# A three-block decoder layer on one core: new instruction orders with TensorE's 64-column work grouped, context parts made from a transposed load, v projected in 128 columns

## The chip, the cores and the metric

The kernel runs on one core of one Trainium2 chip. The metric is the device time of one execution in microseconds (us), as the median of several runs. The trace shows one profiled execution; times inside it count from the start of its span.

## What is computed

The input is x of shape 32 x 64 x 256 (2,048 tokens) and a context of shape 32 x 64 x 64. Three blocks follow one another, each as `x = layernorm(x + block(x))`:

```
x = layernorm(x + attn(x))        # 16 heads of 16, ternary weights, int8 per-token activations, rope
x = layernorm(x + xattn(x, ctx))  # 32 query heads of 8 on 8 key heads; k = v = ctx
x = layernorm(x + ffn(x))         # 8 experts, top 2 by sigmoid gate, plus one shared expert, silu
```

Attention goes over the 64 tokens of a sequence. In the reference's bitlinear, x is rounded per token to 127 steps of its largest magnitude g, and multiplied with ternary weights.

## The kernel before

The 2,048 tokens are 16 tiles of 128 tokens (two sequences each). A tile goes through stage A (self-attention), stage B (cross-attention) and stage C (the feed-forward block, in five pieces of columns: piece 0 the shared expert and the gate, pieces 1 to 4 two experts each).

The program is written out per engine. Each engine has a function `turn(i, t0, t1, ...)`, a hand-written list of steps in which the steps of different tiles stand interleaved (t0 the newest tile, t4 or t5 the oldest); a loop calls it once per tile. Each engine runs its list strictly in order, and steps on different engines meet through semaphores. So one turn of TensorE's list is the period of the whole kernel once the pipe is full, and the order inside a turn decides who waits. Steps marked `if i == n` are the set-up (weight rounding, splitting of the feed-forward weights into a high and a low part, scales), put into the first turns.

What the change and the steps of the prediction touch:

- TensorE writes two kinds of output. Most matmuls fill 128 output columns of the array (`128*128` in the rows). `stack_k`, `stack_q` (L1336, L1343), `scores_a` (L1355), `attend_a` (L1384), `stack_context` (L1417), `stack_x1` (L1427), `scores_b` (L1440), `attend_b` (L1472) and `project_v` (L1323) fill 64 columns (`128*64`), in pairs for the two halves.
- The context of a tile must lie stacked as high part, low part and high part again along the partitions (`cs`). GpSimd makes these parts once for all tiles (`normalise_context`, `context_high`, `context_low`, L1150 to L1163), TensorE transposes them per tile (`stack_context`), and VectorE copies the result out of PSUM (`copy_context`, L565).
- `project_v` computes v in four pieces of 64 output columns, so that both sequences lie where `v_heads` on ScalarE wants them; that takes scales that are spread to the other half by a small matmul (`spread_gv`, L1280).
- `selectors` (L1136, L1137) on GpSimd builds two constant matrices; `exponents_a` and `exponents_b` use them to subtract each row's maximum.
- x is loaded in two parts, `HEAD_TILES = 4` tiles first, so that tile 0 can begin before the rest has come. The peak of each token (L376) and the scales follow from it.
- The chain from stage A to stage B of one tile: `project_out` on TensorE (L1402), `residual_a` (L557) and statistics on VectorE, `rstd` on GpSimd (L1173 to L1178), `norm_a` and `norm_a_high` on ScalarE (L863), `x1_low` on GpSimd (L1195), then `stack_x1` on TensorE.

Of the kernel before, what the change touches and what calls it, by code (L numbers as in the profile page):

```python
# [9 lines left out]
BF16 = mybir.dt.bfloat16  # L10
ALU = mybir.AluOpType
# [24 lines left out]
HEAD_TILES = 4  # L36
C_IDENT = 0
C_SELA = C_IDENT + P
C_SELB = C_SELA + SH
C_DUP = C_SELB + 2 * XP  # L40
C_COS = C_DUP + P
C_SIN = C_COS + SD
C_MASKA = C_SIN + SD
C_HALF = C_MASKA + 2
C_RANK = C_HALF + 2
# [3 lines left out]
def constants():  # L49

    c = np.zeros((P, C_END), np.float32)
    c[:, C_IDENT:C_IDENT + P] = np.eye(P)
    col = np.arange(P)
    for part in range(2):
        c[part * SH:(part + 1) * SH, C_SELA:C_SELB] = -np.eye(SH)
        c[part * 2 * XP:(part + 1) * 2 * XP, C_SELB:C_DUP] = -np.eye(2 * XP)
    for b in range(2):
        c[b * SEQ + col % SEQ, C_DUP + col] = 1.0
        c[b * SEQ:(b + 1) * SEQ, C_HALF + b] = 1.0
# [4 lines left out]
    for h in range(2):  # L64
        c[:, C_MASKA + h] = (col % 32) // SD == h
# [4 lines left out]
def decoder_layer(nc, x, ctx, ctx_v, wq, wk, wv, wo, gate, w1, w2, w3, ws1, ws2, ws3, const, out):  # L70
    ntiles = x.shape[1]
    with ExitStack() as stack:
# [26 lines left out]
        selA = sb("selA", [P, SP_ * P], BF16)  # L99
        selB = sb("selB", [P, XP * P], BF16)  # L100
        dup = cst[:, C_DUP:C_DUP + P]
# [4 lines left out]
        wsum = sb("wsum", [P, 4])  # L106
# [7 lines left out]
        o_c = sb("o_c", [P, 1])  # L114
# [23 lines left out]
        gv = sb("gv", [P, 2, ntiles])  # L138
        gvd = sb("gvd", [P, 2, ntiles])
# [25 lines left out]
        c_parts = sb("c_parts", [P, ntiles, 8 * CPITCH], F16)  # L165
# [13 lines left out]
        gate_s = sb("gate_s", [P, 3, NE])  # L179
# [5 lines left out]
        cs = sb("cs", [P, 2, 2, 4, SEQ], F16)  # L185
# [5 lines left out]
        with ExitStack() as early:  # L191
# [41 lines left out]
        rsA_ready, att_ready, quant2, o_scale = sig("rsA_ready"), sig("att_ready"), sig("quant2", 4), sig("o_scale")  # L233
# [100 lines left out]
        def _(dve):  # L334
# [345 lines left out]
            def turn(i, t0, t1, t2, t3, t4, t5):  # L680
# [5 lines left out]
                if t4 is not None:  # L686
                    gated(t4, 1)
# [982 lines left out]
```

## Time and profile before

| | us |
|---|---|
| median of 3 runs (437.83 to 438.36) | 437.89 |
| the profiled execution, its own time | 438.52 |
| its span, first to last instruction | 436.6 |
| TensorE matmul busy | 390.7 (89%) |
| VectorE busy | 352.9 (81%) |
| ScalarE busy | 275.3 (63%) |
| GpSimd busy | 165.4 (38%) |

A busy time is the union of the engine's instructions; the share alone does not tell which engine sets the end, since the start and the tail of the pipe have other limits than its middle.

### The profile page before, as it was taken

How to read it: one execution, taken by the hardware profiler on the slowest of the kernel's cores; microseconds unless marked ns; L12 is line 12 of the kernel's file. 1: busy time of each engine (PE TensorE's matmuls, PEld its weight loads, DVE VectorE, ACT ScalarE, POOL GpSimd, SP SyncE). 2: the span in 40 equal slices, each digit the busy share in tenths (PEclk: the TensorE clock that was granted, in tenths of full speed). 3: DMA queues.
4: the chain of work that ended last, by engine and by line, in shares of the span. 5: the costliest groups of instructions: out<-in, count | busy, mean ns of one | idle time of the engine just before them, and what ended most of it. 6: DMA issues, size and time to landing. Idle time of an engine off the chain costs nothing.

```text
span 436.6 us, 14374 instructions
## 1 busy us (share of the span) xinstructions
PE 390.7 (89%) x5599; PEld 324.7 (74%) x5614; DVE 352.9 (81%) x1020; ACT 275.3 (63%) x654; POOL 165.4 (38%) x324
## 2 busy tenths in 40 slices
PE   0363869999999999999999999999999999999984
PEld 0252657788888888888888888888888888887863
DVE  4997775888888888978888888888888989877653
ACT  1236664767676776768586857676767768565532
POOL 7527643541614252433434341615242513222211
PEclk9999995799999999999999999999999999999998
DMA  8930000000000000000000000000000000000000
GB/s 275 376 137 0 2 2 2 2 4 2 2 16 2 14 4 14 2 16 3 2 15 2 15 2 15 2 14 4 14 2 14 4 14 3 14 3 14 2 12 25
DMA packets 6914, 11.58 MB, mean 27 GB/s; under 512 B 832, under 2 KB 5696, under 8 KB 6464
## 3 DMA queue, kind: packets, MB, share of 16 engines
q1 hardware_dynamic: 6848, 10.67, 6.9%
q8 instruction: 44, 0.72, 0.7%
q14 instruction: 22, 0.18, 0.1%
HBM read 8.57 MB, written 2.10 MB: 24 GB/s over the span
## 4 chain that ended last, share of the span: by engine, by line
PE 81%; DVE 2%; POOL 1%; ACT 1%; issue 1%; POOLq 0%; DVEq 0%
PE UP L1501 25%; PE ACC L1523 13%; PE PB L1472 8%; PE TR L1509 5%; PE PB L1440 4%; PE PA L1384 3%; PE PB L1457 3%; PE PB L1459 3%; PE PA L1371 2%; PE PB L1417 2%; PE PA L1355 2%; PE PB L1427 2%; PE PA L1373 2%; PE PA L1336 2%; PE PA L1343 2%; PE TR L1485 1%
## 5 line engine op out<-in xcount | busy, mean ns | idle before, releaser
L1010 ACT ACTIVATE th<-UP,gate_s 128x128 f32<-128x128 f32 x128 | 40.1, 366 | 40.2 <-PE UP L1501 40.2
L1186 POOL TENSOR_TENSOR rope<-rope_c,rope_s 128x256 f32<-128x256 f32 x16 | 13.9, 870 | 114.7 <-DVE rope_s L490 114.7
L1501 PE MATMUL UP<-w13h,xTh 128*128 128x512 f32 (+1 forms) x160 | 54.6, 423 | 0.9 <-DVE xTl L597 0.9
L569 DVE TENSOR_REDUCE mB<-PB 128x8 f32<-128x512 f32 x64 | 43.5, 691 | 11.2 <-PE PB L1440 11.0
L969 ACT ACTIVATE probsB<-PB,b_scale 128x512 f32<-128x512 f32 x64 | 44.0, 693 | 8.3 <-PE PB L1459 8.3
L1523 PE MATMUL ACC<-w2h,hTh 128*128 128x256 f32 x144 | 47.5, 330 | 0.9 <-DVE hTl L670 0.9
L1501 PE MATMUL UP<-w13l,xTh 128*128 128x512 f32 (+1 forms) x160 | 46.6, 373 | 0.0
L1501 PE MATMUL UP<-w13h,xTl 128*128 128x512 f32 (+1 forms) x160 | 46.6, 373 | 0.0
L1523 PE MATMUL ACC<-w2h,hTl 128*128 128x256 f32 x144 | 40.2, 279 | 0.0
L1523 PE MATMUL ACC<-w2l,hTh 128*128 128x256 f32 x144 | 40.2, 279 | 0.0
L645 DVE SCALAR_TENSOR_TENSOR ug<-th,UP 128x256 f32<-128x256 f32 (+1 forms) x80 | 31.1, 389 | 10.9 <-ACT th L1010 9.5
L670 DVE TENSOR_TENSOR hTl<-TR,hTh 128x256 fp32r<-128x256 f32 (+1 forms) x80 | 31.5, 394 | 9.4 <-ACT hTh L1021 9.4
L662 DVE SCALAR_TENSOR_TENSOR hh<-UP,gate_s,ug 128x128 f32<-128x128 f32 x128 | 38.1, 339 | 0.2
L1021 ACT CAST hTh<-TR 128x256 fp32r<-128x256 f32 (+1 forms) x80 | 28.1, 351 | 15.5 <-PE TR L1509 13.5
L1472 PE MATMUL PB<-vB,probsB 128*64 128x18 f32 x1024 | 36.4, 214 | 0.0
L1457 PE MATMUL PB<-mTB,selB 128*128 128x128 bf16 x256 | 34.6, 221 | 1.0 <-ACT probsB L969 0.5
L1472 PEld LDWEIGHTS PB<-vB,probsB 128*64 128x64 f32 x1024 | 33.3, 140 | 2.8
L1459 PE MATMUL PB<-xs,cs 128*128 128x64 f16 x512 | 34.4, 193 | 0.0
L1501 PEld LDWEIGHTS UP<-w13h,xTl 128*128 128x128 f32 x160 | 29.3, 190 | 6.1
L1501 PEld LDWEIGHTS UP<-w13l,xTh 128*128 128x128 f32 x160 | 29.2, 190 | 5.5
L1202 POOL TENSOR_TENSOR resB<-attB,x 128x256 f32<-128x256 f32 x16 | 11.8, 735 | 56.2 <-DVE attB L591 56.2
L930 ACT ACTIVATE probsA<-PA,a_scale 128x512 f32<-128x512 f32 x32 | 22.0, 687 | 15.2 <-PE PA L1373 14.1
(175 smaller groups left out, 1089.4 us busy)
## 6 DMA issues: line engine op xcount, KB each, us to landing
w<-w SPq DMA_DIRECT2D x4, 512.0 KB, 10.1
out<-y SPq DMA_DIRECT2D x16, 128.0 KB, 1.7
x_all<-x SPq DMA_DIRECT2D x1, 1536.0 KB, 9.6
vB<-ctx_v SPq DMA_DIRECT2D x1, 1152.0 KB, 12.0
w2f<-w SPq DMA_DIRECT2D x1, 1024.0 KB, 6.8
x_all<-x SPq DMA_DIRECT2D x1, 512.0 KB, 6.0
c_all<-ctx SPq DMA_DIRECT2D x1, 512.0 KB, 10.4
watt<-wq SPq DMA_DIRECT2D x1, 256.0 KB, 2.7
```

The costliest lines, as they stand in the source:

```text
L569: V.tensor_reduce(mB[:, k * 8:k * 8 + 8], heads(PB[k % 2][:], SEQ), axis=AX.X, op=ALU.max).then_inc(mB_done, 1)
L645: V.scalar_tensor_tensor(out=ug[:, k, 0:w], in0=th[:, k, 0:w], scalar=1.0, in1=UP[k][:, 0:w], op0=ALU.add, op1=ALU.mult).then_inc(u_ready, 1)
L662: last = V.scalar_tensor_tensor(out=hh[:, k, e * P:(e + 1) * P], in0=UP[k][:, w + e * P:w + (e + 1) * P], scalar=gate_s[:, 2, ex:ex + 1], ...
L670: V.tensor_tensor(hTl[:, k, 0:w], TR[:, 0:w], hTh[:, k, 0:w].bitcast(F32), ALU.subtract).then_inc(hTl_ready, 1)
L969: S.activation(probsB[:, 4 * k:4 * k + 4].rearrange("p h t -> p (h t)"), PB[k % 2][:], ACT.Exp, scale=b_scale[:, t:t + 1]).then_inc(probsB ...
L1010: last = S.activation(th[:, k, e * P:(e + 1) * P], UP[k][:, e * P:(e + 1) * P], ACT.Tanh, scale=gate_s[:, 1, ex:ex + 1] if n else 0.5)
L1021: S.copy(hTh[:, k, 0:w], TR[:, 0:w]).then_inc(hTh_ready, 1)
L1457: T.matmul(PB[n % 2][:, first:first + P], selB[:, hp * P:(hp + 1) * P], mTB[:], start=True, stop=False)
L1459: last = T.matmul(PB[n % 2][:, first + b * SEQ:first + (b + 1) * SEQ], cs[:, c, b, 2 * half:2 * half + 2].rearrange("p h t -> p (h t)"), x ...
L1472: last = T.matmul(PB[0][b * SEQ:(b + 1) * SEQ, first:first + 2 * (XD + 1)], probsB[:, hp, b * SEQ:(b + 1) * SEQ], vB[:, t, b, hp // 8 * 2 ...
L1501: last = T.matmul(UP[m % 2][:, 0:w_], a[:, t % 2, k], (w13h, w13l)[w][:, k, first:first + w_], start=(n == 0), stop=(n == 5))
L1523: last = T.matmul(ACC[:, 0:HID], a[:, m % 2, e * P:(e + 1) * P], w[:, ex], start=(m == 0 and n == 0), stop=(m == NB - 1 and e == 1 and n = ...
```

## The change

- All five engines get new orders. On TensorE the 64-column steps stand together: `attend_b` with `stack_k` and `stack_q`, `stack_x1` between the two halves of `scores_a`, `scores_b` with `attend_a`.
- `stack_context` and `copy_context` go. The context is loaded a second time, transposed and into four groups of 32 partitions (four DMAs of 512 KB). Per tile, three small GpSimd operations make the parts (`context_parts`) and four VectorE operations spread them over the heads (`spread_context`), into a double-buffered `cs`.
- `project_v` becomes two matmuls of 256 columns in the 128-column kind; the scale spreading (`spread_gv`, `v_scales_copy`) goes, with one scale per token instead.
- The selector matrices come by DMA (786 KB). The ones in `vB` come with its load.
- `HEAD_TILES` is 2. In the first turns the order of the set-up is another: the weight sums and rounding of wq and wk go ahead of the peaks of x.
- Smaller: one step less in the rounding of the attention's output (`att_scale`), one instruction instead of two in `gate_powers`, and the high part of the maxima by a maximum of a value with itself instead of a copy.

```diff
-HEAD_TILES = 4
+HEAD_TILES = 2
...
+            sp.dma_start(select[:], sel).then_inc(ld_sel, 16)
+            for slot in range(4):
+                sp.dma_start(cT[slot * 32:(slot + 1) * 32].rearrange("p t n -> p (t n)"), ctx_t).then_inc(ld_ctxt, 16)
...
-            def copy_context(t):
-                dve.wait_ge(cs_ps, at(t, cs_ps, 1))
-                if t > 0:
-                    dve.wait_ge(eB_ps, at(t, eB_ps, 0))
-                V.tensor_copy(cs[:].rearrange("p c b h t -> p (c b h t)"), PB[1][:].bitcast(F16)).then_inc(cs_ready, 1)
+            def spread_context(t):
+
+                dve.wait_ge(c_ready, at(t, c_ready, 1))
+                if t > 1:
+                    dve.wait_ge(eB_ps, at(t - 1, eB_ps, 0))
+                for h in range(4):
+                    last = V.tensor_scalar(cs[:, t % 2, :, :, h], c_part[:].rearrange("p (c b t) -> p c b t", c=2, b=2),
+                                           cst[:, C_MASKB + h:C_MASKB + h + 1], None, ALU.mult)
+                last.then_inc(cs_ready, 1)
...
-                V.tensor_scalar(gate_s[:, 1], gate_s[:, 0], 0.5, None, ALU.mult)
-                V.tensor_tensor(gate_s[:, 2], gate_s[:, 0], gate_s[:, 0], ALU.mult).then_inc(sh_ready, 1)
+                V.scalar_tensor_tensor(out=gate_s[:, 1], in0=gate_s[:, 0], scalar=4.0, in1=gate_s[:, 0],
+                                       op0=ALU.mult, op1=ALU.mult).then_inc(sh_ready, 1)
...
-            def selectors():
-                pool.wait_ge(ld_cst, 16)
-                G.tensor_copy(heads(selA[:], SEQ), each(cst[:, C_SELA:C_SELB], SH, SEQ))
-                G.tensor_copy(heads(selB[:], SEQ), each(cst[:, C_SELB:C_DUP], 2 * XP, SEQ)).then_inc(select_ready, 1)
...
+                G.tensor_scalar(cn[:], cT[:, t], inv, None, ALU.mult).then_inc(c_scaled, 1)
+                pool.wait_ge(c_scaled, at(t, c_scaled, 1))
+                G.tensor_tensor(c_hi[:], cn[:], cst[:, C_LOW:C_LOW + 1].broadcast_to([P, HID]), ALU.mult).then_inc(c_half, 1)
+                pool.wait_ge(c_half, at(t, c_half, 1))
+                G.tensor_tensor(c_part[:], cn[:], c_hi[:], ALU.subtract).then_inc(c_ready, 1)
...
-                for b in range(2):
-                    for h in range(2):
-                        for k in range(KC):
-                            last = T.matmul(PA[1][h * SEQ:(h + 1) * SEQ, b * P:(b + 1) * P], xqT[:, k, b * SEQ:(b + 1) * SEQ],
-                                            wv_t[:, k].rearrange("p (h two d) -> p h two d", two=2, d=SD)[:, :, h],
-                                            start=(k == 0), stop=(k == KC - 1))
+                for k in range(KC):
+                    last = T.matmul(PA[1][:, 0:HID], xqT[:, k], wv_t[:, k], start=(k == 0), stop=(k == KC - 1))
```

The first place is TensorE in a full turn, before. A row gives the line, the operation, output<-inputs and the columns of output by columns streamed; x16 is how many in a row. L1472 is `attend_b`, L1336 and L1343 stack k and q, L1523 a piece of the feed-forward's second matmul, L1509 a transpose for it, L1355 `scores_a`.

```order
L1472 MATMUL PB<-vB,probsB 64x18 x16
L1336 MATMUL PA<-ident,qk_parts 64x128 x16
L1343 MATMUL PA<-ident,qk_parts 64x128 x16
L1523 MATMUL ACC<-w2h,hTh 128x256
L1523 MATMUL ACC<-w2h,hTl 128x256
L1523 MATMUL ACC<-w2l,hTh 128x256
L1472 MATMUL PB<-vB,probsB 64x18 x16
L1509 MATMUL TR<-cst,hh 128x128 x2
L1355 MATMUL PA<-ks,qs 64x128 x16
L1501 MATMUL UP<-w13h,xTh 128x512 x2
```

Behind it the same place of the changed kernel (L1415 is now `attend_b`, L1294 and L1301 the stacking, L1452 the transpose, L1444 the feed-forward's first matmul, L1313 `scores_a`, L1370 `stack_x1`).

```order
L1415 MATMUL PB<-vB,probsB 64x18 x16
L1294 MATMUL PA<-ident,qk_parts 64x128 x16
L1415 MATMUL PB<-vB,probsB 64x18 x16
L1301 MATMUL PA<-ident,qk_parts 64x128 x16
L1452 MATMUL TR<-cst,hh 128x128 x2
L1444 MATMUL UP<-w13h,xTh 128x512 x2
L1444 MATMUL UP<-w13h,xTl 128x512 x2
L1444 MATMUL UP<-w13l,xTh 128x512 x2
L1313 MATMUL PA<-ks,qs 64x128 x8
L1370 MATMUL PB<-ident,x_parts 64x128 x16
L1313 MATMUL PA<-ks,qs 64x128 x8
```

The stretches of 64 columns were cut by one of 128 columns before and after the second `attend_b`; now all four steps are one stretch, and `stack_x1` stands between the halves of `scores_a`. Over a whole turn there were nine stretches of 64 columns before (one of them `project_v`), and there are four now, so 18 changes of kind per turn become 8.

The second place is VectorE in a full turn, where the context's copy stood before (L565, between pieces of the feed-forward: L645 `gated`, L662 `times_up`).

```order
L480 BN_AGGR stB<-stB 128x2
L662 SCALAR_TENSOR_TENSOR hh<-UP,gate_s,ug 128x128 x2
L645 SCALAR_TENSOR_TENSOR ug<-th,UP 128x256
L565 COPY cs<-PB 128x1024
L662 SCALAR_TENSOR_TENSOR hh<-UP,gate_s,ug 128x128 x2
L670 TENSOR_TENSOR hTl<-TR,hTh 128x256
```

In the changed kernel the four spreading operations (L566) come behind both residuals, just after the statistics of stage A that GpSimd waits for.

```order
L634 SCALAR_TENSOR_TENSOR gate_s<-rt 128x8
L556 SCALAR_TENSOR_TENSOR resA<-TR,ga,x_all 128x256
L640 SCALAR_TENSOR_TENSOR gate_s<-gate_s 128x8
L478 BN_STATS stA<-resA 128x6
L483 BN_AGGR stA<-stA 128x2
L680 SCALAR_TENSOR_TENSOR resC<-ACC,x 128x256
L566 TENSOR_SCALAR cs<-c_part,cst 128x4x64 x4
L648 SCALAR_TENSOR_TENSOR ug<-th,UP 128x256
```

So one reading of PSUM became four operations from SBUF to SBUF, at another place.

The third place is VectorE's first work, before: the peaks of four tiles ahead of the weights.

```order
L343 TENSOR_REDUCE wabs<-watt 128x1 x2
L376 TENSOR_REDUCE peak<-x_all 128x4
L382 TENSOR_SCALAR peak<-peak 128x4
L384 RECIPROCAL q_inv<-peak 128x4
L386 TENSOR_SCALAR q_inv<-q_inv 128x4
L350 TENSOR_SCALAR wscale<-ACC 128x2
L352 RECIPROCAL winv<-wscale 128x2
L363 TENSOR_SCALAR wround<-watt,winv 128x512
```

And after: the rounding of wq and wk first, then the peaks of two tiles.

```order
L354 TENSOR_REDUCE wabs<-watt 128x1 x2
L361 TENSOR_SCALAR wscale<-ACC 128x2
L363 RECIPROCAL winv<-wscale 128x2
L373 TENSOR_SCALAR wround<-watt,winv 128x512
L376 TENSOR_SCALAR wround<-wround 128x512
L380 TENSOR_TENSOR score_c<-wscale 128x1
L382 TENSOR_SCALAR score_c<-score_c 128x1
L386 TENSOR_REDUCE peak<-x_all 128x2
```

The weights' work moved into the time before x is there.

## Rows read from the trace of the kernel before

**Rows 1.** The page: TensorE's granted clock in 40 slices, and GB/s moved.
```profile
PEclk9999995799999999999999999999999999999998
...
GB/s 275 376 137 0 2 2 2 2 4 2 2 16 2 14 4 14 2 16 3 2 15 2 15 2 15 2 14 4 14 2 14 4 14 3 14 3 14 2 12 25
```

**Rows 2.** Busy time by stretch: length, each engine, granted clock, DMA share, GB/s.
```profile
63.50:86.73 23.23, 21.62 (x274) 17.66 (x277) 15.57 (x43) 12.88 (x29) 10.87 (x17) 0.63 0.01 2
86.73:110.02 23.29, 23.22 (x352) 19.42 (x354) 20.06 (x62) 15.99 (x40) 7.61 (x16) 1.00 0.01 2
366.17:388.18 22.01, 22.01 (x341) 18.86 (x342) 18.04 (x60) 14.47 (x36) 5.33 (x16) 1.00 0.02 8
406.70:436.60 29.90, 21.32 (x179) 17.98 (x179) 16.05 (x54) 10.55 (x31) 5.37 (x17) 0.93 0.04 14
```

**Rows 3.** Timeline of TensorE in a full turn: start, duration, line, operation.
```profile
203.10 1.11 PE L1472 MATMUL PB<-vB,probsB 128*64 128x18 f32 x32
204.05 0.62 PE L1336 MATMUL PA<-ident,qk_parts 128*64 128x128 f16 x16
204.50 0.62 PE L1343 MATMUL PA<-ident,qk_parts 128*64 128x128 f16 x16
205.05 0.39 PE L1523 MATMUL ACC<-w2h,hTh 128*128 128x256 f32 x1
...
205.60 1.11 PE L1472 MATMUL PB<-vB,probsB 128*64 128x18 f32 x32
206.64 0.44 PE L1509 MATMUL TR<-cst,hh 128*128 128x128 f32 x2
...
210.78 0.64 PE L1417 MATMUL PB<-ident,c_parts 128*64 128x128 f16 x16
211.25 0.61 PE L1427 MATMUL PB<-ident,x_parts 128*64 128x128 f16 x16
```

**Rows 4.** VectorE groups of the whole run: count, busy, mean ns.
```profile
L565 DVE COPY cs<-PB 128x1024 f16<-128x1024 f16 x16 | 11.0, 685 | 0.0
L591 DVE TENSOR_TENSOR attB<-PB,rsB 128x256 f32<-128x256 f32 x16 | 6.8, 424 | 0.6
```

**Rows 5.** Timeline of GpSimd and VectorE around 223 us.
```profile
222.83 0.73 POOL L1187 TENSOR_TENSOR rope<-rope_c,rope_s 128x256 f32<-128x256 f32 x1
...
222.93 0.66 DVE L637 TENSOR_SCALAR gate_s<-gate_s 128x8 f32<-128x8 f32 x1
223.50 0.15 DVE L638 TENSOR_TENSOR gate_s<-gate_s 128x8 f32<-128x8 f32 x1
```

**Rows 6.** Timeline of the start: all engines.
```profile
7.63 1.22 DVE L376 TENSOR_REDUCE peak<-x_all 128x4 f32<-128x1024 f32 x1 [2.81 <-DMA x_all<-x]
...
12.57 2.00 DVE L366 TENSOR_SCALAR wround<-wround 128x512 f32<-128x512 f32 x1
...
31.03 1.88 DVE L438 TENSOR_SCALAR a_scale<-peak_all,score_c 128x12 f32<-128x12 f32 x1
...
49.39 2.02 DVE L457 TENSOR_SCALAR gv<-peak,cst,v_c 128x12 f32<-128x12 f32 x2
...
12.15 2.14 POOL L1137 CAST selB<-cst 128x2048 bf16<-128x2048 f32 x1
...
30.98 1.90 POOL L1150 TENSOR_TENSOR c_all<-c_all,peak_inv 128x1024 f32<-128x1024 f32 x1 [7.01 <-DVE peak_inv L431]
...
24.03 1.07 PE L1336 MATMUL PA<-ident,qk_parts 128*64 128x128 f16 x16 [4.63 <-POOL qk_parts L1191]
...
63.50 0.72 PE L1336 MATMUL PA<-ident,qk_parts 128*64 128x128 f16 x16 [1.93 <-POOL qk_parts L1191]
...
36.05 1.14 ACT L855 CAST w13h<-w 128x1156 fp32r<-128x1156 f32 x1
```

**Rows 7.** Timeline of VectorE and GpSimd: the chain from stage A to stage B.
```profile
224.62 0.47 DVE L557 SCALAR_TENSOR_TENSOR resA<-TR,ga,x_all 128x256 f32<-128x256 f32 x1
...
208.35 0.68 POOL L1195 TENSOR_TENSOR x_parts<-x,x_parts 128x256 f16<-128x256 f32 x1
```

More of the change, by code:

```diff
@@ L64, in constants, with selectors, decoder_layer @@
     for h in range(2):
-        c[:, C_MASKA + h] = (col % 32) // SD == h
+        c[:, C_MASKA + h] = (row % 32) // SD == h
+    for h in range(4):
+        c[:, C_MASKB + h] = (row % 32) // XD == h
+    c[:, C_LOW] = (row // 32 == 1) | (row // 32 == 2)
     c[:, C_RANK:C_END] = (NE - np.arange(NE)) / (2.0 * NE)
     return c
-def decoder_layer(nc, x, ctx, ctx_v, wq, wk, wv, wo, gate, w1, w2, w3, ws1, ws2, ws3, const, out):
+def selectors():
+    s = np.zeros((P, (SP_ + XP) * P), np.uint16)
+    minus_one = np.uint16(0xBF80)
+    for part in range(2):
+        for head in range(SH):
+            s[part * SH + head, head * SEQ:(head + 1) * SEQ] = minus_one
+        for head in range(2 * XP):
+            first = SP_ * P + head * SEQ
+            s[part * 2 * XP + head, first:first + SEQ] = minus_one
+    return s
+def decoder_layer(nc, x, ctx, ctx_t, ctx_v, sel, wq, wk, wv, wo, gate, w1, w2, w3, ws1, ws2, ws3, const, out):
     ntiles = x.shape[1]
@@ L455, in v_scales @@
                 tiles = part_tiles(part)
[L456 to L464 removed]
+                V.tensor_scalar(v_scale[:, tiles], peak[:, tiles], v_c[:, 0:1], None, ALU.mult).then_inc(gv_ready, 1)
             def low_part_w13(n):
@@ new lines, in turn @@
+                if i == 6:
+                    low_part_w13(2)
+                if i == 5:
+                    v_scales(1)
+                if i == 2:
+                    weight_sums(3)
+                if t3 is not None:
+                    gate_select(t3)
+                if i == 0:
+                    weight_sums(1)
+                if i == 5:
+                    low_part_w13(0)
+                if t1 is not None:
+                    residual_a(t1)
+                if t3 is not None:
+                    gate_powers(t3)
@@ L788, in turn @@
+                if t1 is not None:
+                    sums(t1, stA, resA, resA_ready, bnA)
+                if i == 4:
+                    peaks_tiles(2)
+                if t1 is not None:
+                    mean_variance(t1, stA, bnA, varA_ready)
+                if t4 is not None:
+                    residual_c(t4)
                 if i == 1:
                     ternary(1)
-                if t0 is not None:
-                    rope_part(t0, 0)
+                if t1 is not None:
+                    spread_context(t1)
@@ L839, in _ @@
+                if t2 is not None:
+                    denominators_b(t2)
+                if i == 2:
+                    weight_scales(1)
+            run(dve, turn, 4, 5)
         @block.scalar
@@ L1618, in turn @@
                     exponents_b(t2, 1)
+                if t1 is not None:
+                    transpose_xq2(t1, reader((hTl_ready, t4, 5), (xTl_ready, t3, 1), (xqT_ready, t0, 1), (resA_ready, t2, 1)))
+                if t4 is not None:
+                    down(t4, 4)
+                if t2 is not None:
+                    exponents_b(t2, 2)
+                if t1 is not None:
+                    project_out(t1)
                 if i == 1:
                     gather_peaks(0)
-            run(pe, turn, 3, 6)
+                if t3 is not None:
+                    up(t3, 2)
+                if t2 is not None:
+                    exponents_b(t2, 3)
+            run(pe, turn, 4, 6)
 def kernel(x, ctx_512, L0_attn_w_q, L0_attn_w_k, L0_attn_w_v, L0_attn_w_o, L0_ffn_gate_w, L0_ffn_w1, L0_ffn_w2,
```

562 lines of the change are left out of this document (228 added, 334 removed).

## Prediction

> **What bounds the kernel now.** I read first the busy time by stretches, because the page's 89% for TensorE is a mean over a start, a full pipe and a tail. Once the pipe is full, a turn takes 23.29 us and TensorE is busy for 23.22 us of it, at the full clock [rows 2]. Twelve such turns stand one after another, from 86.73 to 366.17 us (279.44 / 12 = 23.29). There TensorE is the bound, without a gap worth naming; VectorE is next with 20.06 us, ScalarE has 15.99 and GpSimd 7.61. So in this middle, 64% of the span, a microsecond of TensorE's work that goes is a microsecond per turn, until VectorE stops it.
>
> The start is of another kind. TensorE first stacks k of tile 0 at 24.03 us and of tile 2 at 63.50, each time after waiting for GpSimd's part of q and k [rows 6]: the latency of stage A's chain and of the set-up on VectorE count there, not TensorE's work. From 63.50 to 86.73 TensorE is busy for 21.62 us, but its granted clock is 0.63 on average [rows 2], and the clock line shows the dip [rows 1]: it fell from the 2.4 to the 1.2 GHz level about where TensorE had waited at 63.50. That stretch is TensorE's work too, at a low clock. The tail, from 366.17, is 70.4 us: one more full turn of 22.01 us, then ever fewer tiles, in which one tile's own latency counts.
>
> **TensorE's turn, part by part.** The timeline of a full turn gives what a step takes, start to start [rows 3]. `stack_context` takes 211.25 - 210.78 = 0.47 us, and it is gone: -0.47. Grouping: the same `attend_b` half takes 204.05 - 203.10 = 0.95 us when another 64-column step follows, and 206.64 - 205.60 = 1.04 us when a 128-column one follows. Stacking k, followed by its like, takes 0.45 us; stacking q, followed by a 128-column matmul, 0.55. So a change of kind costs 0.09 to 0.10 us. I take 0.085, as I have not read both directions everywhere. The new order has 8 changes per turn for 18: 10 x 0.085 = -0.85. `project_v` streams as much as before (eight matmuls of 128 columns two abreast, now two of 256), so it counts as nothing beyond its two changes of kind, which are among the ten. Sum: -1.32, taken as -1.3 us. The turn becomes 22.0 us. With the higher price for a change it would be 21.8, with none 22.8.
>
> **VectorE's turn.** It loses the copy, 0.69 us [rows 4], about 0.15 for `att_scale` (as small as L638 in [rows 5]), and the slow instruction in `gate_powers`: L637 took 0.66 us for 8 elements, and its neighbour L638 0.15 [rows 5]. L637 began while GpSimd's L1187 ran and ended 0.03 us after it, so some 0.5 us were a wait. The new single instruction I count at 0.15, the wait saved. Added are four operations of 256 16-bit elements, SBUF to SBUF. No row has these. Below, they cost a quarter of the copy's 0.69, that is 0.17 each; above, what 256 elements of 32 bits cost, 0.42 (L591) [rows 4]. I take 0.25, nearer to the copy, as it too moves 16-bit elements. So 20.06 - 0.69 - 0.15 - 0.66 + 4 x 0.25 = 19.6 us, and 19.2 to 20.2 with the bounds. That is below 22.0, so VectorE isn't the bound by its work. If its cover in TensorE's turn went, each of these would show in full; with 2.4 us left it is covered, unless waits come on top (a rival below).
>
> **GpSimd's turn.** Three operations of 256 elements per tile, about 0.7 each by L1187 and L1195 (0.73, 0.68) [rows 5, 7]: +2.1 on 7.61 us. Hidden by its idle time, except where `quantise`, `add_rope` and `qk_low`, which are queued behind `context_parts`, become late. `context_parts` has a tile of lead over its reader, and `cs` has two buffers; the wait for `c_ready` on VectorE should have long been satisfied. I count nothing.
>
> **The start.** Four rows show what goes [rows 6]. (a) VectorE waited 2.81 us for x to come at 7.63 and then reduced four tiles in 1.22; the weights' rounding now fills that wait, and two tiles take about 0.6. (b) Rounding took 2.00 us at 12.57 while GpSimd built a selector (12.15 for 2.14 us); without that it costs what is left of it beyond some 0.5, as the selectors come by DMA: -1.5. Together (a) and (b) are worth 2.5 to 4 us, and I take 3. (c) L438 took 1.88 us at 31.03, beside GpSimd's L1150 of 1.90 over the whole context. The latter is now 256 elements, 0.7 us: -1.2. (d) The two scale operations of L457 at 49.39 took 2.02 us, and they are now one small one, at an earlier place: -1.8. All four lie on VectorE's way to the next rope, so I take them at full value: 3 + 1.2 + 1.8 = -6.0 until k of tile 2 is stacked. From -2 (only the rows' contention, half of it on the path) to -9.
>
> More is loaded: 2.1 MB of transposed context and 0.79 of selectors, less 0.08 of constants, ahead of the feed-forward weights. At the 376 GB/s of the second slice [rows 1] that is 7.5 us. The loads ended in the third slice (137 GB/s, so about a third of its 10.9 us, at 26), and will end at some 33. The first reader of these weights is ScalarE's L855, at 36.05 before [rows 6] and perhaps at 31.5 now; its load ends about 3 us before the last (1.2 MB follow it), at 30.4. Just covered. If it is late, the rounding of the attention's output waits behind L855 on ScalarE, and up to 3 us of the gain go.
>
> The stretch from 63.50 to 86.73: the same savings, without a full turn's work and partly at half clock: -2 us. It is 0 if latency sets it, and -5 if the clock does not fall this time.
>
> **The tail.** The turn from 366.17 has TensorE busy all through [rows 2], so -1.3. The next two have ever fewer groups to join and wait for one tile's chain: -0.7 and -0.4. In all -2.4 (-1 to -3.4).
>
> **Sum.** Against the profiled execution's own 438.5 us (span 436.6, 1.9 around it): -6.0 - 2.0 - 12 x 1.3 (15.6) - 2.4 = -26.0, so 412.5. The median of the runs is 0.6 below the profiled one: 411.9, and I say 412.
>
> **The rivals.**
>
> *VectorE becomes the bound through waits for GpSimd.* L637 shows such a wait: 0.5 us behind one GpSimd instruction. `spread_context` stands right behind the statistics that let GpSimd's `rstd` start, and about where `qk_low` runs, so its four operations can each meet one. Then 4 x 0.5 on 19.6 to 20.2 is 21.6 to 22.2, plus the 0.6 or so for which an in-order engine waits at fresh results: a turn of up to 22.8, 0.8 above mine, 12 x 0.8 = +9.6: 421.5. Against it: GpSimd is busy for less than half of a turn, and one of its operations seldom covers four. The Trainium skill (SBUF — State Buffer, section SBUF: two separate sides) says of the port pair that VectorE's fast modes share with GpSimd that it is "an exclusive lock, not a bandwidth split", so the one that comes later blocks for the whole instruction. By that rule every spread operation beside GpSimd work waits in full, as L637 did, and GpSimd behind it, and the time would be this rival's.
>
> *The chain from A to B has too little room.* In the old order `resA` starts at 224.62, and the last step ahead of `stack_x1` ends, a turn on, at 208.35 + 0.68 + 23.29 = 232.3: 7.7 us [rows 7]. In the new order the work on TensorE from `project_out` to `stack_x1` is one `up` piece (1.6 us), half of `exponents_b` with its change (0.5), the group `attend_b` and stacking (2.9), two transposes, another `up` (1.6) and a quarter: some 6.7 us from `resA`. If the waits in the queues of ScalarE and GpSimd stay as they were, TensorE stalls for 1.0 us per turn: 12 x 1.0 = +12, 424. For it: the distances. Against it: the five kinds of step sum to some 5 us without waits, and the queues were reordered too.
>
> *The same chain, and the kernel gets slower.* The three new GpSimd operations (2.1 us) land in that chain: 7.7 + 2.1 - 6.7 = 3.1 us of stall per turn. With 13 turns that takes back 40 us: 412 + 40 = 452. It decides from 2.0 us of stall per turn on (26 / 13). Against it: `context_parts` stands behind `x1_low` of the earlier tile in GpSimd's list, not ahead.
>
> *Grouping gives nothing* because the 0.09 is the tail of an instruction, and shows wherever its successor needs another buffer. Then only 0.47 goes: 412 + 12 x 0.85 = 422. Against it: the 0.45 and 0.55 of the two stackings are alike in all but their successor's kind.
>
> *The clock does not fall in the start*, as TensorE's waits are shorter: 3 to 4 us better, 408.
>
> **How the numbers follow.** My forecast, full turns of 21.8 to 22.2 us: 0.55, with 407 to 417 around it. VectorE's waits 0.14; room too small by about 1 us 0.12; grouping worth nothing 0.06; the better clock 0.09; slower 0.04. The unknown costs of the start (+4, -3) and of the tail (+1.4, -1) add to each. The range 403 to 423 takes in the first, the better clock, the first rival and half of the others, and leaves less than 2 in 10 out. A difference of 0.2% (0.9 us) is about what a measurement can tell from no change. Faster 0.95, same 0.01, slower 0.04.
>
> **What would show it.** The length of a full turn: 22.0 with TensorE busy for nearly all of it is my case; the same with gaps ahead of `stack_x1` is the second rival. A mean of the `spread_context` operations above 0.42 us is the first. `attend_b` to stacking and back at 0.95 and 0.45 confirms the price of a change of kind. The stacking of k for tile 2 should start at about 57.5. I am wrong if full turns stay above 22.6, or if the start does not move.

## The result, and the profile after

The changed kernel takes 415.4 us (median of 4 runs, 414.94 to 415.7) where the kernel before took 437.86 on the same chip (437.48 to 438.36): ratio 0.9486, 95% interval 0.9469 to 0.9502, so 22.5 us faster. The forecast was 412.0. The span of the profiled execution is 413.4 us, 23.2 less than before.

The page of the changed kernel, as [rows 1] shows of before: busy time of each engine, TensorE's granted clock and the bytes moved in 40 slices, and the first line of the chain that ended last.

```profile
PE 362.7 (88%) x5243; PEld 307.4 (74%) x5258; DVE 339.4 (82%) x1031; ACT 274.5 (66%) x654; POOL 186.8 (45%) x363
...
PEclk9999996899999999999999999999999999999997
...
GB/s 289 287 273 254 0 2 2 3 2 2 15 3 15 2 4 15 2 15 3 16 2 15 2 16 2 15 2 15 4 14 2 12 6 2 14 4 14 15 4 23
...
PE 56%; DVE 18%; issue 7%; ACT 2%; POOL 2%; DVEq 0%; POOLq 0%; ACTq 0%
```

Two things stand out. The loads fill nearly four slices instead of three. And 18% of the chain is VectorE's, where it was 2% before; TensorE no longer decides alone.

Busy time by stretch, with the columns of [rows 2]. A line gives from:to and the length, then for TensorE, its weight loads, VectorE, ScalarE and GpSimd the busy time and the number of instructions, then the granted clock as a share of full speed, the DMA share and GB/s. The first is the stretch behind the stacking of k of tile 2, the second a full turn, the third the first turn of the tail, and the fourth the last 28.9 us.

```profile
63.95:84.67 20.72, 18.13 (x280) 15.11 (x283) 14.24 (x42) 13.37 (x30) 13.87 (x22) 0.75 0.01 2
193.14:214.93 21.79, 21.38 (x330) 18.38 (x328) 19.68 (x62) 16.29 (x41) 10.88 (x23) 1.00 0.03 9
346.12:367.90 21.78, 21.54 (x352) 18.74 (x351) 18.71 (x66) 14.64 (x37) 7.84 (x19) 1.00 0.03 9
384.50:413.40 28.90, 20.98 (x180) 17.92 (x179) 16.41 (x55) 10.73 (x32) 5.35 (x17) 0.93 0.05 15
```

A full turn is 21.79 us for 23.29, and TensorE is idle for 0.41 us of it, where it had 0.07 before. The timeline of TensorE, at the place of [rows 3] in the next turn, shows where; an entry in brackets is idle time and what ended it.

```profile
214.09 1.11 PE L1415 MATMUL PB<-vB,probsB 128*64 128x18 f32 x32
215.04 0.62 PE L1294 MATMUL PA<-ident,qk_parts 128*64 128x128 f16 x16
215.49 1.06 PE L1415 MATMUL PB<-vB,probsB 128*64 128x18 f32 x32
216.40 0.62 PE L1301 MATMUL PA<-ident,qk_parts 128*64 128x128 f16 x16
216.95 0.44 PE L1452 MATMUL TR<-cst,hh 128*128 128x128 f32 x2
...
218.70 0.41 PE L1313 MATMUL PA<-ks,qs 128*64 128x128 f16 x8
219.35 0.64 PE L1370 MATMUL PB<-ident,x_parts 128*64 128x128 f16 x16 [0.23 <-DVE attB L594]
```

`attend_b` takes 0.95 and 0.91 us, start to start, as both halves are now followed by a 64-column step. `stack_x1` (L1370) waits for `attB`, the last step of VectorE's list ahead of it. In the full turns this wait is 0.20 to 0.25 us by the profile, and 0.36 in the one turn of the window above; the two turns behind that one have 0.28 us of idle time each. VectorE at that time:

```profile
212.19 0.48 DVE L556 SCALAR_TENSOR_TENSOR resA<-TR,ga,x_all 128x256 f32<-128x256 f32 x1 [0.63 <-PE TR L1360]
212.59 0.88 DVE L640 SCALAR_TENSOR_TENSOR gate_s<-gate_s 128x8 f32<-128x8 f32 x1
213.39 0.42 DVE L478 BATCH_NORM_STATS2 stA<-resA 128x6 f32<-128x256 f32 x1
...
214.40 0.87 DVE L566 TENSOR_SCALAR cs<-c_part,cst 128x256 f16<-128x256 f16 x4
...
218.77 0.42 DVE L594 TENSOR_TENSOR attB<-PB,rsB 128x256 f32<-128x256 f32 x1
```

From L556 on, VectorE has no gap above 0.15 us until `attB`. In every full turn `gate_powers` (L640) takes 0.88 or 0.89 us for 8 elements. GpSimd's rows beside it, for the place of [rows 5]:

```profile
212.28 1.17 POOL L1176 TENSOR_TENSOR qk_parts<-rope,qk_parts 128x512 f16<-128x512 f32 x1 [0.84 <-ACT qk_parts L887]
214.33 0.22 POOL L1158 TENSOR_SCALAR stA<-stA 128x1 f32<-128x1 f32 x1 [0.89 <-DVE stA L483]
```

L640 ends at 213.47 and L1176 at 213.45: the same sort of wait as L637 showed in [rows 5]. A second operation of 8 elements, L622 in the routing, meets GpSimd too:

```profile
210.03 0.72 POOL L1171 TENSOR_TENSOR rope<-rope_c,rope_s 128x256 f32<-128x256 f32 x1 [5.14 <-DVE rope_s L493]
210.20 0.58 DVE L622 SCALAR_TENSOR_TENSOR rt<-rt 128x8 f32<-128x8 f32 x1
```

It takes 0.58 us in the full turns; before, at its other place (L619, 221.19 us), it took 0.22. The four spreading operations (L566) take 0.22 us each, start to start, while GpSimd is at single columns.

The start, against [rows 6], from the timelines of all engines.

```profile
20.02 1.06 PE L1294 MATMUL PA<-ident,qk_parts 128*64 128x128 f16 x16 [4.86 <-POOL qk_parts L1176]
...
37.89 1.15 ACT L855 CAST w13h<-w 128x1156 fp32r<-128x1156 f32 x1 [5.85 <-DMA w<-gate]
38.95 0.51 ACT L867 ACTIVATE rnd<-att,ga 128x256 f32<-128x256 f32 x1
39.49 0.42 ACT L873 ACTIVATE xq<-rnd 128x256 bf16<-128x256 f32 x1
39.96 0.39 PE L1351 MATMUL TR<-identb,xq 128*128 128x128 bf16 x2 [8.08 <-ACT xq L873]
...
42.74 1.06 PE L1294 MATMUL PA<-ident,qk_parts 128*64 128x128 f16 x16 [1.31 <-POOL qk_parts L1176]
63.95 0.64 PE L1294 MATMUL PA<-ident,qk_parts 128*64 128x128 f16 x16 [0.87 <-POOL qk_parts L1176]
```

k of tile 0 is stacked at 20.02 us for 24.03, 4.0 us earlier. k of tile 2 is stacked at 63.95 for 63.50: all of it is lost in between. ScalarE waits 5.85 us for the feed-forward weights at L855, the rounding of the attention's output (L867, L873) is queued behind it, and TensorE waits 8.08 us for that. The windows of the load show why the weights are late; the last two columns are the DMA engines' busy share and GB/s.

```profile
10.00:15.00 5.00, 2.67 (x10) 1.57 (x10) 4.22 (x14) 1.15 (x3) 2.37 (x4) 1.00 1.11 390
15.00:20.00 5.00, 0.16 (x1) 0.00 (x0) 4.80 (x5) 2.24 (x6) 2.55 (x3) 1.00 0.95 198
20.00:25.00 5.00, 3.87 (x51) 3.10 (x51) 4.13 (x10) 1.01 (x1) 0.00 (x0) 1.00 1.02 206
25.00:30.00 5.00, 4.27 (x60) 3.88 (x61) 2.98 (x14) 2.48 (x5) 2.79 (x4) 1.00 0.94 320
```

For 10 us the DMA engines are busy and move half of the 390 GB/s before, and under two thirds of the 320 behind. These are the four DMAs that each fill 32 partitions.

By the stackings of k (before: 24.03, 63.50, 87.61, then 12 turns to 367.06, end 436.6; after: 20.02, 63.95, 84.67, then 12 turns to 346.12, end 413.4) the 23.2 us divide as: until tile 2, +0.45; the stretch behind it, -3.4; twelve turns, 279.45 to 261.45, -18.0; the tail, 69.5 to 67.3, -2.3. A second profile of the same kernel, taken later, has k of tile 2 at 63.15, so the start is known to about 1 us: +0.45 in one, -0.35 in the other.

### The profile page after: what moved, and what is told of

It reads as the page before. It is cut to its first block, busy times and chain, and to the rows that moved or that the text cites. A ratio compares the mean times of both kernels' runs of the same rounds, so it can differ in the third digit from the quotient of the medians.

```text
span 413.4 us, 13713 instructions
## 1 busy us (share of the span) xinstructions
PE 362.7 (88%) x5243; PEld 307.4 (74%) x5258; DVE 339.4 (82%) x1031; ACT 274.5 (66%) x654; POOL 186.8 (45%) x363
## 4 chain that ended last, share of the span: by engine, by line
PE 56%; DVE 18%; issue 7%; ACT 2%; POOL 2%; DVEq 0%; POOLq 0%; ACTq 0%
PE UP L1444 15%; PE ACC L1465 13%; PE PB L1383 4%; PE PA L1342 3%; PE TR L1452 3%; DVE cs L566 3%; PE PB L1400 2%; PE PB L1402 2%; DVE gate_s L640 2%; PE PB L1370 2%; DVE ug L648 2%; PE PA L1331 2%; PE PA L1329 2%; DVE resA L556 2%; DVE attB L594 1%
## 5 line engine op out<-in xcount | busy, mean ns | idle before, releaser
L572 DVE TENSOR_REDUCE mB<-PB 128x8 f32<-128x512 f32 x64 | 42.3, 683 | 12.6 <-PE PB L1383 12.5
L1444 PE MATMUL UP<-w13h,xTh 128*128 128x512 f32 (+1 forms) x160 | 51.9, 405 | 0.2 <-DVE xTl L600 0.2
L1171 POOL TENSOR_TENSOR rope<-rope_c,rope_s 128x256 f32<-128x256 f32 x16 | 12.8, 797 | 78.5 <-DVE rope_s L493 78.5
L1465 PE MATMUL ACC<-w2h,hTh 128*128 128x256 f32 x144 | 45.9, 319 | 1.1 <-DVE hTl L673 1.1
L1444 PE MATMUL UP<-w13h,xTl 128*128 128x512 f32 (+1 forms) x160 | 46.6, 372 | 0.0
L1444 PE MATMUL UP<-w13l,xTh 128*128 128x512 f32 (+1 forms) x160 | 46.4, 371 | 0.0
L1415 PE MATMUL PB<-vB,probsB 128*64 128x18 f32 x1024 | 35.3, 213 | 1.8 <-ACT probsB L969 1.8
L1415 PEld LDWEIGHTS PB<-vB,probsB 128*64 128x64 f32 x1024 | 33.1, 140 | 3.7 <-ACT probsB L969 1.9
L1400 PE MATMUL PB<-mTB,select 128*128 128x128 bf16 x256 | 34.8, 222 | 1.0 <-ACT probsB L969 0.5
L907 ACT ACTIVATE vA<-PA,v_scale 64x128 f32<-64x128 f32 x64 | 23.5, 367 | 16.4 <-PE PA L1283 14.5
L1444 PEld LDWEIGHTS UP<-w13l,xTh 128*128 128x128 f32 x160 | 29.0, 188 | 5.7
L1444 PEld LDWEIGHTS UP<-w13h,xTl 128*128 128x128 f32 x160 | 29.0, 188 | 5.5
L1400 PEld LDWEIGHTS PB<-mTB,select 128*128 128x128 bf16 x256 | 25.0, 98 | 10.7 <-issue 8.1
```

The lines of the kernel that those rows point to most:

```text
L572: V.tensor_reduce(mB[:, k * 8:k * 8 + 8], heads(PB[k % 2][:], SEQ), axis=AX.X, op=ALU.max).then_inc(mB_done, 1)
L1400: T.matmul(PB[n % 2][:, first:first + P], selB[:, hp * P:(hp + 1) * P], mTB[:], start=True, stop=False)
L1415: last = T.matmul(PB[0][b * SEQ:(b + 1) * SEQ, first:first + 2 * (XD + 1)], probsB[:, hp, b * SEQ:(b + 1) * SEQ], vB[:, t, b, hp // 8 * 2 ...
L1444: last = T.matmul(UP[m % 2][:, 0:w_], a[:, t % 2, k], (w13h, w13l)[w][:, k, first:first + w_], start=(n == 0), stop=(n == 5))
L1465: last = T.matmul(ACC[:, 0:HID], a[:, m % 2, e * P:(e + 1) * P], w[:, ex], start=(m == 0 and n == 0), stop=(m == NB - 1 and e == 1 and n = ...
```

## The experiments

Each kernel was timed beside runs of the kernel before on the same chip. That kernel's median was 436.4 to 437.2 us there, so ratios are compared. Turns are read from the stackings of k in each trace.

**Three on the start.** The transposed context in one DMA of 128 partitions with the same bytes:

```diff
-            for slot in range(4):
-                sp.dma_start(cT[slot * 32:(slot + 1) * 32].rearrange("p t n -> p (t n)"), ctx_t).then_inc(ld_ctxt, 16)
+            sp.dma_start(cT[:].rearrange("p t n -> p (t n)"), ctx_t).then_inc(ld_ctxt, 16)
```

> The changed kernel, but the transposed context comes by one DMA over all 128 partitions (the same 2.1 MB, repeated in DRAM) instead of four DMAs over 32 partitions each. Theory 1, the narrow DMAs move slowly (the cores' DMA engines moved 198 and 206 GB/s from 15 to 25 us, 390 before them) and so make the feed-forward weights late: the loads end near 31 us instead of 38.5, ScalarE's wait ahead of L855 shrinks from 5.85 us to about 0 to 1, k of tile 2 is stacked some 5 us earlier, time 410 us. Rival, it is the 2.8 MB more that make them late, in whatever form: no change, 415.4 us.

Measured: 411.3 us, ratio 0.9412 (0.9391 to 0.9432), against 0.9486. The windows of the load:

```profile
15.00:20.00 5.00, 0.14 (x3) 0.06 (x4) 4.88 (x5) 2.15 (x6) 2.54 (x3) 1.00 0.98 419
20.00:25.00 5.00, 3.80 (x51) 3.04 (x51) 4.09 (x11) 1.01 (x1) 0.00 (x0) 1.00 1.02 375
```

The same bytes move at twice the rate. The edit changes three things at once, the width, the number of DMAs and the source, which lies in DRAM four times now; the width is the likely one, as the weights' DMAs of 512 KB each, into 128 partitions, ran at 320 to 343 GB/s in the changed kernel too, but no run separates the three. L855 starts at 31.68 without a wait, and k of tile 2 is stacked at 58.87. The full turns are as in the changed kernel.

The weights left late, and the splitting put behind the rounding, in ScalarE's and VectorE's lists:

```diff
-                if i == 5:
-                    high_part_w13(0)
...
+                if i == 5:
+                    high_part_w13(0)
```

> The changed kernel, but the first of the feed-forward weights' four high parts (ScalarE, L855) stands behind the rounding of the attention's output and the high part of q and k, and VectorE's matching low part behind residual_a. The loads stay as they are. Theory 1, what costs is that the rounding for tile 0 is queued behind L855: TensorE's wait of 8.1 us ahead of the transpose at 39.96 shrinks to about 2, k of tile 1 is stacked at some 37 us instead of 42.7, and the time falls by 5 us to 410. Rival, the chain of stage A is as long anyway and the weights would be late for the next step: less than 1 us.

Measured: 411.81 us, ratio 0.9425 (0.9408 to 0.9442). ScalarE's timeline:

```profile
31.88 0.51 ACT L867 ACTIVATE rnd<-att,ga 128x256 f32<-128x256 f32 x1
32.42 0.42 ACT L873 ACTIVATE xq<-rnd 128x256 bf16<-128x256 f32 x1
37.28 2.21 ACT L855 CAST w13h<-w 128x1156 fp32r<-128x1156 f32 x2 [1.97 <-DMA w<-gate]
```

The rounding comes 7 us earlier, with the weights still late (37.28 us). TensorE's wait for it falls from 8.08 to 1.20 us. k of tile 1 is stacked at 39.90, where 37 was expected, and k of tile 2 at 59.49.

> The changed kernel with both edits: one wide DMA for the transposed context, and the first high part behind the rounding. Theory 1, both remove the same wait, so they do not add: 409.5 us, 0 to 1 us below the better of the two alone. If they add (404 us or less), there are two waits.

Measured: 410.42 us, ratio 0.9393 (0.9377 to 0.9409), k of tile 2 at 58.93. By the spans, from 413.4, the edits alone give 4.0 and 3.2 us and both 5.0; by the ratios, from 0.9486, 3.2, 2.7 and 4.1. Either way both give little more than one: they take away mostly the same wait, once by its cause, once by what was queued behind it.

**The price of a change of kind, from the kernel before.** Only TensorE's order is edited, six changes fewer per turn, none of the other engines touched:

```diff
-                if t4 is not None:
-                    down(t4, 0)
...
+                if t4 is not None:
+                    down(t4, 0)
...
-                if t1 is not None:
-                    exponents_a(t1, 0)
...
+                if t1 is not None:
+                    exponents_a(t1, 0)
```

(and `attend_a(t1, 1)` moved up in the same way)

> The kernel before, and only TensorE's order touched at three places: the second half of attend_b directly behind the stacking of q, scores_b 1 directly behind scores_b 0, the second half of attend_a directly behind scores_b 3. That takes 6 of the 18 changes between 64 and 128 columns out of a turn. At my price of 0.085 us a turn falls by 0.5 us and the kernel by 13 x 0.5 = 6.6, to 431.3 us. If a change costs 0.13, as the larger fall of TensorE's work in the changed kernel lets suppose: 10 us, to 428. Rival, grouping gives nothing: 437.9, or more if a moved step now waits.

Measured: 428.12 us, ratio 0.979 (0.9757 to 0.9824). A full turn is 22.56 us (two stackings of k at 199.19 and 221.75), 0.73 less: 0.12 per change. TensorE's order alone brings 8.7 us, some 40% of what the whole change brings, and its idle time is 0.07 us in the turn as before, so no new wait blurs this.

```profile
199.19 0.62 PE L1336 MATMUL PA<-ident,qk_parts 128*64 128x128 f16 x16
...
201.85 0.64 PE L1355 MATMUL PA<-ks,qs 128*64 128x128 f16 x16
```

The price is a mean over unlike places. From the stacking of k to `scores_a`, the same steps take 2.66 us here and 2.96 before (204.05 to 207.01): 0.30 for two changes. Around `scores_b` it is 0.23 for two (1.28 for 1.51), and around `attend_a` 0.13 (1.68 for 1.81).

**The stacking of the context, from the kernel before:** a `return` for every tile but the first in `stack_context` and `copy_context`, so that the context of tiles 1 to 15 is left out.

> The kernel before, in which stack_context on TensorE and copy_context on VectorE run for tile 0 alone and every later tile reads tile 0's context; so it leaves out the context of tiles 1 to 15, and its output is not the reference's. Theory (TensorE's own time bounds a full turn): the 0.47 us of stack_context go from each of the 12 full turns and from the two or three around them, 6 to 7 us, about 430.5, ratio 0.985; the 0.69 us on VectorE are worth nothing. Rival (VectorE's copy was on the path too): a turn shorter by over 0.6 us, 428 or less. Rival (neither was on the path): no difference.

Measured: 430.08 us, ratio 0.9851 (0.9821 to 0.9882). A full turn of it:

```profile
200.61:223.45 22.84, 22.77 (x340) 18.97 (x339) 19.58 (x60) 16.46 (x41) 8.80 (x20) 1.00 0.02 8
```

The turn shrinks by 0.45 us, which is TensorE's share. VectorE's 0.69 were worth nothing there.

**The wait that is left in the turn.** `gate_powers` moved, in VectorE's list of the changed kernel, from behind `residual_a` to right behind `gate_select`:

```diff
+                    gate_powers(t3)
...
-                if t3 is not None:
-                    gate_powers(t3)
```

> The changed kernel with one step moved: gate_powers (one 8-element operation that took 0.88 us beside GpSimd's qk_low) stands right behind gate_select on VectorE, ahead of residual_a, where GpSimd is idle. Theory (each full turn still has a chain residual_a, gate_powers, statistics, ..., attB, stack_x1 on TensorE, whose wait of 0.2 to 0.36 us at stack_x1 is what is left above TensorE's own work): the operation shrinks to about 0.2 us, the wait at stack_x1 goes, full turns shrink from 21.79 to about 21.5 us, in all 3 to 4 us faster than the changed kernel, about 412, ratio to the kernel before about 0.941. Rival (the wait is covered elsewhere, the turn is TensorE's own work): full turns stay at 21.8 and the ratio at 0.949.

Measured: 409.85 us, ratio 0.9385 (0.9357 to 0.9412). VectorE there, and the turn:

```profile
209.46 0.17 DVE L640 SCALAR_TENSOR_TENSOR gate_s<-gate_s 128x8 f32<-128x8 f32 x1
210.06 0.48 DVE L556 SCALAR_TENSOR_TENSOR resA<-TR,ga,x_all 128x256 f32<-128x256 f32 x1 [0.43 <-PE TR L1359]
...
191.54:212.91 21.37, 21.32 (x334) 18.45 (x333) 19.24 (x63) 16.44 (x40) 11.03 (x22) 1.00 0.03 9
```

The operation falls from 0.88 to 0.17 us, the wait at `stack_x1` goes, and the turn is 21.37 us, 0.42 less (about 0.3 was expected). The direction held and the size was too small, because the idle time written at `stack_x1` is not the whole loss there. TensorE at the place:

```profile
195.20 0.41 PE L1312 MATMUL PA<-ks,qs 128*64 128x128 f16 x8
195.45 0.61 PE L1369 MATMUL PB<-ident,x_parts 128*64 128x128 f16 x16
```

Start to start, the first half of `scores_a` takes 0.25 us when `stack_x1` follows at once. In the changed kernel it took 0.65 (218.70 to 219.35), of which the profile wrote 0.23 as idle. The difference of 0.40 is nearly the whole 0.42.

**Changes of kind put back.** In the changed kernel a transpose goes between the second `attend_b` and `stack_q`, and a quarter of `down` between `stack_x1` and the second half of `scores_a`:

```diff
+                    transpose_h(t4, 1, reader((hTl_ready, t4, 1)))
...
-                    transpose_h(t4, 1, reader((hTl_ready, t4, 1)))
...
+                    down(t4, 0)
...
-                    down(t4, 0)
```

> The changed kernel with two 128-column steps of TensorE put back into stretches of 64-column work: a transpose between the second attend_b and stack_q, a quarter of the feed-forward's second matmul between stack_x1 and the second half of scores_a. That is four changes of kind more per turn, no work more. Theory (a change of kind costs 0.12 us, as the regrouped kernel before suggests): full turns grow by 0.48 us, to 22.25, and the time by 6 to 7 us to about 422, ratio 0.963. By the prediction's price of 0.085 it would be 0.34 per turn and 4.5 us. Rival (the gain was latency of other steps and not the price of a change): no difference, or one that shows as new waits on TensorE.

Measured: 418.78 us, ratio 0.9593 (0.9562 to 0.9624). A turn is 22.07, only 0.28 more. Taken alone that says 0.07 per change. But the transpose and `down` also fill the time in which TensorE had waited: the first half of `scores_a` takes 0.27 us, start to start, where it took 0.65, and the wait at `stack_x1` is gone. A new one, 0.16 us ahead of the moved transpose, shows in a single full turn. So the number mixes two things, the price of four changes and the wait that went. The expected 0.48 was missed, and so was the ratio, 0.9593 for 0.963. The same edit in the kernel without the wait:

> The changed kernel with gate_powers ahead of residual_a, which took the wait ahead of stack_x1 away and left full turns of 21.40 us, and with the two 128-column steps put back into the 64-column stretches. Theory: a change of kind costs TensorE about 0.12 us; with the wait in place four more cost only 0.29 us per turn because they used up the wait first, so without it they must cost 0.44 to 0.50: full turns of 21.84 to 21.90 us. Rival (a change costs 0.07, as the 0.29 taken alone says): 21.68. By the prediction's 0.085: 21.74.

Measured: 418.15 us, ratio 0.9573 (0.9545 to 0.9601). The windows:

```profile
194.00:215.94 21.94, 21.94 (x336) 18.58 (x334) 19.42 (x62) 16.51 (x40) 11.02 (x22) 1.00 0.03 9
```

21.94 against 21.37 is 0.57 for four changes: 0.14 each, above the 0.44 to 0.50 that was expected for the four, and far from 0.07 and 0.085 each. TensorE is busy for the whole turn.

**The size of the first load.** `HEAD_TILES` back at 4:

```diff
-HEAD_TILES = 2
+HEAD_TILES = 4
```

> The changed kernel with HEAD_TILES back at 4: the first load of x and the first reduction of peaks take four tiles again. Theory (k of tile 0 is stacked earlier because the rounding of the weights left the path and because less of x is waited for; what is won there is waited away for the context's load): k of tile 0 is stacked 1 to 1.5 us later, at 21 to 21.5, and the time stays within 1 us of the changed kernel. Rival (the head of the load sets the time): 1 us or more slower. Rival (the smaller first load delays the rest of x and costs more than it gives): faster.

Measured: 416.23 us, ratio 0.9512 (0.9475 to 0.955), beside the changed kernel itself on the same chip:

> The changed kernel as it is, so that the others of this call can be compared with it on the same chip: ratio to the kernel before 0.947 to 0.950, full turns of 21.79 us.

Measured: 415.3 us, ratio 0.9507 (0.9482 to 0.9532), just above the ratio expected, with an interval that holds the first one. In the profile with four tiles, k of tile 0 is stacked at 20.92, just short of the 21 to 21.5 expected (19.90 in the repeat), and ScalarE's wait for the weights ends at 40.18 (37.02), so k of tile 2 comes at 66.29 (63.15). The profiled execution shows 3 us, the medians 0.9 with intervals that overlap. The size of the first load is worth between nothing and 3 us; these runs don't settle it.

**The three good edits together**, the wide DMA, the splitting behind and `gate_powers` ahead:

> The changed kernel with three edits together: the transposed context as one DMA of 128 partitions, the splitting of the first feed-forward weights put behind the rounding of the attention's output on ScalarE and VectorE, and gate_powers ahead of residual_a. If the gains of the start (ratio 0.939 with the first two) and of the full turns (12 times 0.26) are independent, as theory has it, the ratio is about 0.932, some 407 us. If the third does nothing, it is 0.939, as without it.

Measured: 406.22 us (404.95 to 407.54), ratio 0.9313 (0.9278 to 0.9348), as 0.932 had it: the start and the turns add. It is the fastest version of this study, some 30 us faster than the kernel before. k of tile 2 is stacked at 58.31 and the turn is 21.37 us.

## Why the prediction was right, and where not

**TensorE's turn: right cause, two sizes off that partly cancelled.** -1.3 us were forecast, -1.50 came. The price of a change of kind was 0.085; measured alone it is 0.12 (six taken out of the kernel before) and 0.14 (four put back). The stacking of the context, 0.47, came out at 0.45. With 0.14 the turn should shrink by 10 x 0.14 + 0.45 = 1.85. The kernel without the wait at `stack_x1` did shrink by 23.29 - 21.37 = 1.92; the changed kernel gave 0.42 of it back in that wait. With 0.12 each it would be 1.65. So 0.085 was mis-sized. It isn't that only one direction had been read: in the trace of before the last L1523 ahead of the second `attend_b` takes 0.21 us, start to start, and one ahead of its like 0.12, so the other direction reads 0.09 too. The single steps show only a part: of the 0.30 us that two changes cost around `attend_b`, 0.20 stand in the two steps next to the change and the rest in steps further on. And the wait was missing from the forecast turn.

**VectorE's turn: 19.68 for 19.6, a total that came out by luck.** The "0.5 us were a wait", of `gate_powers`, were taken as saved with the instruction. The new single instruction meets another GpSimd operation (L1176 instead of L1187) and takes 0.88 us, more than the two that it replaces (0.66 and 0.15): 0.73 above its term. L622, which the forecast didn't name, takes 0.36 more at its new place. The spreading was 4 x 0.22 where 4 x 0.25 stood. With these the sum would have been 20.6; that 0.9 us went elsewhere, in small differences of many operations, was not foreseen and is not explained here. The order of the list, not the number of instructions, decides whether such an operation pays, as moving it showed.

**GpSimd's turn: +2.1 forecast, and +2.1 measured.** The 7.61 us of [rows 2] belong to an early turn; a window of the kernel before at 204 us has 8.77, and the like one after 10.88. `c_ready` never held VectorE up in a full turn. Hidden, as said.

**The start: -6.0 forecast, +0.45 measured. This is the step that failed.** The four terms were there: stacking of tile 0 is 4.0 us earlier for the 3 of (a) and (b); the scale operations of (c) and (d) took 0.23 us each at their new places (L449 at 26.66, L467 at 33.36) instead of 1.88 and 2.02. k of tile 2 was to be stacked at 57.5 us and was at 63.95, so the prediction's own sign of being wrong, a start that does not move, was there. The failed sentence is "Just covered". It took 376 GB/s for the whole load, which all but ended at 38.5 us instead of 33, and the weights that L855 waits for came at 37.9 instead of 30.4. "Up to 3 us of the gain go" was too small as well: of the 4.0 us won by tile 0, 0.7 were left when k of tile 1 was stacked (42.74 us, before 43.47). With the load wide, tile 2 is stacked at 58.87 us, and with both edits at 58.93: -4.6, so even then 1.4 short of -6.0. The rest lies between the stackings of tiles 1 and 2: 20.03 us before, 21.21 after, 21.04 with both edits, where term (d) should have made it shorter by 1.8. It isn't the clock, which was 1.00 in all three stretches. With the splitting behind and the load narrow it was 19.59 (39.90 to 59.49). Why this stretch grew was not tested and stays open.

The Trainium skill (SBUF — State Buffer, section Door 1: The DMA port swizzle) says that a transfer into partitions 0 to 31 reaches 8 of the 16 ports, with an upper bound of about 218 GB/s; its section Summary: rules for kernel authors advises one DMA over 128 partitions. The traces agree: 198 and 206 GB/s in the narrow windows, 419 in the wide one. By that rule the context's 2.1 MB last some 10 us, not 5.6, an estimate with the Trainium skill's 218 GB/s. The weights would then have come at some 34.5 in the forecast, late for L855 at 31.5, and the 3.4 us from there to 37.9 would still be missing.

**The stretch behind tile 2: -2 forecast, -3.4 measured.** The clock did fall again (0.75 on average for 0.63 [rows 2]), so the rival in which it does not fall did not come about. TensorE was busy for 18.13 us of 20.72 there, 3.5 less than before. How that divides between the clock, the lighter work and the other starting point, no run here tells apart. In the run with the wide load it was 0.50 from 60 to 70 us.

Before tile 2 the clock seems to matter little. In the first profile of the changed kernel it was 1.00 all the way from 20.02 to 63.95 us; in the second it was 0.80 on average from 19.90 to 41.87 and 0.73 from there to 63.15. The second was 0.8 us earlier at tile 2 all the same.

**The tail: -2.4 forecast, -2.3 measured.**

**The rivals.** VectorE as the bound through waits: a mean above 0.42 us for the spreading was the sign, and it was 0.29. But the wait exists, once in the turns' order with `gate_powers`, and once with the spreading itself, when it meets L1176 in one of the first turns:

```profile
82.84 1.16 POOL L1176 TENSOR_TENSOR qk_parts<-rope,qk_parts 128x512 f16<-128x512 f32 x1 [0.73 <-ACT qk_parts L887]
83.01 1.65 DVE L566 TENSOR_SCALAR cs<-c_part,cst 128x256 f16<-128x256 f16 x4
```

1.65 us for four, against 0.87: one of them waited 0.8. The Trainium skill's rule of the exclusive lock (SBUF — State Buffer, SBUF: two separate sides), weighed in the prediction, agrees with these rows and with L640. It was the "every" that was wrong: in full turns the spreading operations run beside GpSimd's single-column ones (L1158 and those behind it, 0.22 to 0.58 us) and take 0.22 us each, without a wait. There the measurement doesn't bear out the rule as the prediction read it. L622, ending 0.03 us behind L1171, is a third case that does.

The chain with too little room: a stall ahead of `stack_x1` was its sign, and there is one, mostly 0.23 us by the profile and 0.40 by the distance between starts, for the 1.0 forecast. It came not from the steps between A and B that I had added up, but from `attB` at the end of VectorE's list, and the experiment with `gate_powers` took it away. Grouping giving nothing: excluded, both by taking changes out and by putting them back. The clock that does not fall: it fell. The kernel getting slower: no sign of it.

So the total, 26.0 forecast and 23.2 by the spans, is near because 6.5 us too much in the start stand against 2.4 too little in the turns and 1.4 in the stretch. That these errors point in opposite directions is luck. The cause of the middle was read rightly, the start was not.

## What to carry to other kernels

When a load grows, ask how many partitions each new transfer fills before taking a rate from a slice of the page, and look at which engine's list holds its first reader: what is queued behind that reader pays for the whole delay. An operation of 8 elements that took 0.66 us beside a long GpSimd operation, and 0.17 elsewhere, has to be moved away from GpSimd's long operations; making it one instruction instead of two doesn't help. And where TensorE mixes 64-column and 128-column matmuls, count the changes of kind per turn: ten fewer were worth some 1.4 us per turn here, the step taken out 0.45.

## What the runs showed of the hardware

- A change between 64-column and 128-column matmuls costs TensorE 0.12 to 0.14 us on average (six removed: 0.73 us; four added: 0.57 us), and 0.07 to 0.15 by place. The Trainium skill (TensorEngine Tiling (Array Packing), section Key Properties) says that changing the tiling mode drains TensorE. A price for each change agrees with that; the drain itself no trace here shows.
- Four DMAs of 512 KB into 32 partitions each moved 198 to 206 GB/s with the DMA engines' busy share at 0.95 to 1.02; the same bytes by one DMA into 128 partitions moved 419, with the share at 0.98. A busy share near one doesn't tell a full rate.
- SyncE's issue of a small DMA behind much outstanding load was held up, and for longer where more bytes were to move or they moved more slowly. SyncE's timeline in the changed kernel, where x2 is the number of DMAs, and last the same pair in the kernel with the wide load:

```profile
5.15 2.49 SPq L309 DMA_DIRECT2D cT<-ctx_t  x4
...
8.15 1.34 SPq L314 DMA_DIRECT2D w<-w  x2
9.53 17.13 SPq L317 DMA_DIRECT2D w<-ws  x2
26.71 1.91 SPq L314 DMA_DIRECT2D w<-w  x2
...
8.16 12.38 SPq L316 DMA_DIRECT2D w<-ws  x2
```

  Two small DMAs take 0.9 us at the head of the list (L303 and L304, 0.43 each). This pair took 17.13 us, so the later weights were not even issued until 26.7 us; with the wide load it took 12.38, and in the kernel before, with 2.8 MB less to load, 6.43 (L306, from 7.92).
